# Placing decays, softplus, attention matmuls and the recurrence's banks anew in a two-layer sequence kernel

**Profiler page.** How to read it: one execution, slowest core, us unless ns; L and a number is a source line. 1 busy time by engine, 2 the same in 40 slices (tenths; PEclk the granted TensorE clock), 3 DMA queues, 4 the chain that set the end, 5 groups by cost and what they waited for, 6 DMA issues and landing times.

```text
span 3318.9 us, 30820 instructions
## 1 busy us (share of the span) xinstructions
PE 2623.6 (79%) x7208; PEld 1313.7 (40%) x7208; DVE 1966.8 (59%) x6585; ACT 1439.5 (43%) x4660; POOL 1037.4 (31%) x913
## 2 busy tenths in 40 slices
PE   3767784479886888688887888688878997699598
PEld 1222542244433343344334343443434444444344
DVE  4766785367755667467656676557656454444422
ACT  3232433245543555445544554445543444344333
POOL 4744454025431344144332354135332000200200
PEclk7587556568985899679886898679876997598688
DMA  3131331013220322123220232113210211011021
GB/s 109 61 87 46 105 109 51 0 45 92 76 70 23 89 80 73 33 63 86 82 59 22 86 87 63 30 53 91 68 55 22 67 55 42 17 60 61 19 77 54
DMA packets 111779, 204.71 MB, mean 62 GB/s; under 512 B 14801, under 2 KB 24424, under 8 KB 111596
## 3 DMA queue, kind: packets, MB, share of 16 engines
q1 hardware_dynamic: 111596, 202.75, 20.7%
HBM read 195.36 MB, written 7.34 MB: 61 GB/s over the span
## 4 chain that ended last, share of the span: by engine, by line
PE 41%; DVE 28%; ACT 15%; issue 7%; POOL 1%; DVEq 0%; POOLq 0%; ACTq 0%
PE p_hid L647 8%; DVE state L1192 7%; PE p_gates L900 7%; PE p_misc L657 4%; ACT cell_t L914 4%; DVE cell L930 3%; DVE add_c L927 3%; DVE weighed L1201 2%; PE p_acc L657 2%; PE p_misc L355 2%; DVE p_gates L924 2%; PE p_hid L583 2%; DVE hist L933 2%; DVE terms L809 2%; ACT cand L911 1%
## 5 line engine op out<-in xcount | busy, mean ns | idle before, releaser
L900 PEld LDWEIGHTS p_gates<-hist,w_hh 22*128 22x128 f32 x2048 | 383.0, 231 | 1236.7 <-DVE hist L933 1073.3
L900 PE MATMUL p_gates<-hist,w_hh 22*128 22x4 f32 x2048 | 468.8, 297 | 485.8 <-DVE hist L933 469.8
L647 PE MATMUL p_hid<-xhat,w 128*128 128x512 f32 x1024 | 612.8, 684 | 1.1 <-ACT hid L705 0.7
L924 DVE SCALAR_TENSOR_TENSOR p_gates<-p_gates,cell 20x4 f32<-20x4 f32 x1024 | 170.7, 167 | 636.4 <-ACT p_gates L910 618.0
L914 ACT ACTIVATE cell_t<-cell 20x4 f32<-20x4 f32 x1024 | 207.7, 203 | 728.4 <-DVE cell L930 728.4
L705 ACT ACTIVATE hid<-p_hid,b1f 128x512 f32<-128x512 f32 x512 | 351.6, 687 | 291.7 <-PE p_misc L657 200.5
L1130 POOL TENSOR_TENSOR drive<-du,rows 128x512 f32<-128x512 f32 x256 | 445.3, 1740 | 67.8 <-DVE state L1192 50.5
L389 POOL TENSOR_TENSOR n_rstd<-n_var,minus_half 128x4 f32<-128x4 f32 x56 | 61.9, 1105 | 1269.5 <-DVE n_var L377 1269.5
L1192 DVE TENSOR_TENSOR_SCAN state<-decay,drive 128x512 f32<-128x512 f32 x256 | 404.9, 1582 | 28.2 <-POOL drive L1134 16.9
L1149 POOL TENSOR_TENSOR y<-y,weighed 128x512 f32<-128x512 f32 x192 | 242.4, 1262 | 573.4 <-DVE weighed L1201 573.0
L933 DVE SCALAR_TENSOR_TENSOR hist<-p_gates,cell_t 20x4 f32<-20x4 f32 x1024 | 162.7, 159 | 275.5 <-ACT cell_t L914 275.5
(11 more groups left out here) (208 smaller groups left out, 3329.0 us busy)
## 6 DMA issues: line engine op xcount, KB each, us to landing
rows<-rows_dram SPq DMA_DIRECT2D x128, 512.0 KB, 5.1
w<-w_dram SPq DMA_DIRECT2D x128, 256.0 KB, 2.7
w<-in_w2T SPq DMA_DIRECT2D x128, 256.0 KB, 2.7
comb_b<-comb_dram SPq DMA_DIRECT2D x64, 512.0 KB, 4.6
rows<-comb_dram SPq DMA_DIRECT2D x128, 128.0 KB, 2.9
w<-in_w1T SPq DMA_DIRECT2D x16, 256.0 KB, 2.6
w_dram<-w SPq DMA_DIRECT2D x16, 256.0 KB, 2.0
out_xT<-result SPq DMA_DIRECT2D x8, 256.0 KB, 2.6
```

The lines of the kernel that those rows point to most:

```text
L647: nc.tensor.matmul(p_hid[:, v % 2, :], w1[:, v // FB, (v % FB) * P:(v % FB + 1) * P], xhat[:, :], start=True, stop=True).then_inc(g_h, 1)
L900: nc.tensor.matmul(p_gates[:, :, t:t + 1], w_hh[:, :], hist[:, :, t:t + 1], start=False, stop=False, skip_group_check=True).then_inc(gates ...
L924: nc.vector.scalar_tensor_tensor(out=gate(32), in0=gate(32), scalar=1.0, in1=cell[32:32 + PE_, :], op0=ALU.add, op1=ALU.mult).then_inc(kee ...
```

**Starting point.**

- median of 3 runs: 3310.76 us (3310.53 to 3321.73)
- profiled execution: time, span: 3320.64 us, 3318.9 us
- TensorE matmul busy: 2623.6 us (79%), 7208 instructions
- TensorE weight load busy: 1313.7 us (40%)
- VectorE busy: 1966.8 us (59%)
- ScalarE busy: 1439.5 us (43%)
- GpSimd busy: 1037.4 us (31%)
- mean granted TensorE clock: 0.777
- chain that ended last: TensorE 41%, VectorE 28%, ScalarE 15%, issue 7%

**Task.**

```python
# layer 0, sequence block: a selective scan over t with 16 states for each of 256 channels
delta = softplus(dt_raw * W_dt[:, 0] + b_dt)
h = exp(delta_t * A) * h + delta_t * b_t * u_t ; y_t = sum_s(h * c_t)
out = (y + xd * D) * silu(z) @ W_out.T
# layer 0, experts: 16 routed experts (top 2) of width 64, and a gated shared one of width 352
# layer 1, sequence block: an LSTM of width 20 over t, then positional attention
g = xg_t + h @ W_hh.T ; i, f, gg, o = split(g)
c = sigmoid(f) * c + sigmoid(i) * tanh(gg) ; h = sigmoid(o) * tanh(c)
mu_t = w0 * mu_(t-1) + w1 / s + w2 * (t + 1) / s        # w from relu(h @ W_mu.T)
w = exp(-(rel - mu)**2 / (2 sigma**2)), causal, divided by its norm ; context = w @ x
# layer 1, experts: 4 MoE layers in a row, 4 experts each (top 2) of width 512, exact gelu
```

**Patch.** The table of decay slots loses steps 4 and 21 and puts two decays into each of steps 0 to 2; behind the last Gelu of a MoE layer ScalarE is told to load the Exp table (for chunks that have a scan beside them, not after the last layer). Softplus of the next chunk starts as soon as `pre` is done, in the tail, and goes on from slot 0 of the next period, spread over 13 steps in place of 9 from slot 6 on. Two PSUM banks alternate between the LSTM's gates and layer 0's accumulator, so the input matmul of the next chunk is issued at the end of layer 0 and no longer at the start of a period. The LSTM's history has two buffers, and the copies at the end of a chunk are gone. Attention matmuls of earlier blocks come two slots sooner, layer 0 starts at slot 4 beside layer 1, and the addition of `x3` comes at step `v` = 4 of the last MoE layer. The semaphores' and loads' changes that follow from this are left out below.

```diff
@@ -113,8 +113,7 @@
 
     w_ih = sbuf("w_ih", [P, P])
     w_hh = sbuf("w_hh", [PE_ + 2, P])
-    hist = sbuf("hist", [PE_ + 2, B, CH + 1])
-    hprev = sbuf("hprev", [PE_ + 2, B, CH])
+    hist = sbuf("hist", [PE_ + 2, 2, B, CH])
     cand = sbuf("cand", [32, B])
     add_c = sbuf("add_c", [64, B])
     cell = sbuf("cell", [64, B])
@@ -170,13 +169,14 @@
     x3 = sbuf("x3", [P, CT])
     result = sbuf("result", [P, CT])
 
-    p_gates = psum("p_gates", [P, B, CH])
+    p_turn = [psum(f"p_turn{k}", [P, CT]) for k in range(2)]
     p_hid = psum("p_hid", [P, 2, CT])
     p_acc1 = psum("p_acc1", [P, CT])
     p_misc1 = psum("p_misc1", [P, CT])
     p_gate = psum("p_gate", [P, CT])
     p_up = psum("p_up", [P, CT])
-    p_acc0 = psum("p_acc0", [P, CT])
+    gate_bank = lambda i: p_turn[i % 2].rearrange("p (b t) -> p b t", b=B)
+    acc0_bank = lambda q: p_turn[q % 2]
 
     class Norm:
 
...
@@ -471,11 +470,13 @@
             yield
             if u:
                 pe.wait_ge(hidw_done, n)
-                nc.tensor.matmul(p_acc0[:, :], w_down[:, u - 1, :], hid0w[:, (u - 1) % 2, :],
+                if u == 1 and q > 1:
+                    pe.wait_ge(h_done, (q - 1) * CH)
+                nc.tensor.matmul(acc0_bank(q)[:, :], w_down[:, u - 1, :], hid0w[:, (u - 1) % 2, :],
                                  start=(u == 1), stop=False).then_inc(down_done, 1)
             yield
         pe.wait_ge(hidw_done, (q + 1) * U0)
-        nc.tensor.matmul(p_acc0[:, :], w_down[:, U0 - 1, :], hid0w[:, (U0 - 1) % 2, :],
+        nc.tensor.matmul(acc0_bank(q)[:, :], w_down[:, U0 - 1, :], hid0w[:, (U0 - 1) % 2, :],
                          start=False, stop=True).then_inc(down_done, 1)
         yield
         yield from norm_pe(n0, 2 * q + 1, res0[:, :], (n0.src_ready, q + 1))
@@ -483,6 +484,12 @@
         for j in range(B):
             mm = nc.tensor.transpose(p_up[:, j * P:(j + 1) * P], tile(x2, j), ident[:, :])
         mm.then_inc(xt_done, 1)
+        yield
+        if q == 0:
+            pe.wait_ge(loaded, 11 * 16)
+        pe.wait_ge(n0.src_ready, q + 1)
+        nc.tensor.matmul(gate_bank(q), w_ih[:, :], x2[:, :].rearrange("p (b t) -> p b t", b=B),
+                         start=True, stop=False, skip_group_check=True).then_inc(in_gates, 1)
 
     def layer0_act(q):
         act = nc.scalar
...
@@ -580,9 +587,9 @@
         for g in range(4):
             if g >= 2:
                 pe.wait_ge(mup_taken, q * 4 + (g - 1))
-            nc.tensor.matmul(p_hid[:, g % 2, :], w_mub[:, g, :], hprev[:, :, :], start=True, stop=True).then_inc(mup_done, 1)
-            yield
-        for _ in range(6):
+            nc.tensor.matmul(p_hid[:, g % 2, :], w_mub[:, g, :], hist[:, q % 2, :, :], start=True, stop=True).then_inc(mup_done, 1)
+            yield
+        for _ in range(4):
             yield
         pe.wait_ge(xt_ready, q + 1)
         pe.wait_ge(esig_done, q + 1)
@@ -704,6 +713,8 @@
                         act.wait_ge(g_y, n * UN + v - 1)
                     nc.scalar.activation(hid1[:, v % 2, :], p_hid[:, v % 2, :], ACT.Gelu,
                                          bias=b1f[:, l * UN + v:l * UN + v + 1]).then_inc(g_gelu, 1)
+                    if v == UN - 1 and l < L - 1 and q + 3 < NCH:
+                        act.preload_act_table(ACT.Exp)
                 yield
         yield from norm_act(n1, q * NL + L)
 
@@ -816,7 +827,10 @@
                 if e:
                     dve.wait_ge(g_summed, m)
                 done = e == E1 - 1
-                nc.vector.tensor_tensor(xl[:, (l + 1) % 2, :] if done else part[:, :], part[:, :] if e else src,
+                first = part[:, :] if l == L - 1 else src
+                if e == 0 and l == L - 1:
+                    dve.wait_ge(g_x, q + 1)
+                nc.vector.tensor_tensor(xl[:, (l + 1) % 2, :] if done else part[:, :], part[:, :] if e else first,
                                         terms[:, e % 2, :], ALU.add).then_inc(n1.src_ready if done else g_summed, 1)
                 if done:
                     dve.sem_inc(g_summed, 1)
@@ -829,10 +843,8 @@
                 if v == UN + 1:
                     weigh(E1 - 1)
                     add(E1 - 1)
-                if l == L - 1 and v == 2 * FB + 3:
-                    dve.wait_ge(g_summed, n * E1 + 1)
-                    nc.vector.tensor_tensor(part[:, :], part[:, :], x3[:, :], ALU.add).then_inc(g_x, 1)
-                    dve.wait_ge(g_x, q + 1)
+                if l == L - 1 and v == 4:
+                    nc.vector.tensor_tensor(part[:, :], src, x3[:, :], ALU.add).then_inc(g_x, 1)
                 yield
         if not isinstance(q, int) or q:
             dve.wait_ge(stored, q * 16)
@@ -885,19 +897,12 @@
 
     def lstm_pe(i):
         pe = nc.tensor
-        pe.wait_ge(n0.out_done, 2 * i + 2)
-        if not isinstance(i, int) or i:
-            pe.wait_ge(h_carried, i + 2)
-            pe.wait_ge(cand_done, i * CH)
-            pe.wait_ge(act_done, i * CH)
-        else:
-            pe.wait_ge(h_carried, 2)
-        nc.tensor.matmul(p_gates[:, :, :], w_ih[:, :], x2[:, :].rearrange("p (b t) -> p b t", b=B),
-                         start=True, stop=False, skip_group_check=True).then_inc(in_gates, 1)
+        pe.wait_ge(h_ready, 2)
         for t in range(CH):
-            if t:
+            if i or t:
                 pe.wait_ge(h_done, i * CH + t)
-            nc.tensor.matmul(p_gates[:, :, t:t + 1], w_hh[:, :], hist[:, :, t:t + 1],
+            before = hist[:, i % 2, :, t - 1:t] if t else hist[:, 1 - i % 2, :, CH - 1:CH]
+            nc.tensor.matmul(gate_bank(i)[:, :, t:t + 1], w_hh[:, :], before,
                              start=False, stop=False, skip_group_check=True).then_inc(gates_done, 1)
             yield
 
...
@@ -930,15 +935,12 @@
             nc.vector.scalar_tensor_tensor(out=cell[32:32 + PE_, :], in0=gate(32), scalar=0.5,
                                            in1=add_c[32:32 + PE_, :], op0=ALU.mult, op1=ALU.add).then_inc(cell_done, 1)
             dve.wait_ge(cell_tanh, n + 1)
-            nc.vector.scalar_tensor_tensor(out=hist[0:PE_, :, t + 1:t + 2], in0=p_gates[64:64 + PE_, :, t:t + 1],
+            if t == 0 and i > 1:
+                dve.wait_ge(mup_done, 4 * (i - 1))
+            nc.vector.scalar_tensor_tensor(out=hist[0:PE_, i % 2, :, t:t + 1], in0=gate_bank(i)[64:64 + PE_, :, t:t + 1],
                                            scalar=1.0, in1=cell_t[64:64 + PE_, :].rearrange("p (b o) -> p b o", o=1),
                                            op0=ALU.add, op1=ALU.mult).then_inc(h_done, 1)
             yield
-        dve.wait_ge(h_done, (i + 1) * CH)
-        if not isinstance(i, int) or i:
-            dve.wait_ge(mup_done, 4 * i)
-        nc.vector.tensor_copy(hprev[0:PE_, :, :], hist[0:PE_, :, 1:CH + 1]).then_inc(h_saved, 1)
-        nc.vector.tensor_copy(hist[0:PE_, :, 0:1], hist[0:PE_, :, CH:CH + 1]).then_inc(h_carried, 1)
 
 
 
@@ -1051,25 +1053,26 @@
         n = u * S + s_
         eng.wait_ge(rows_loaded[n % ROWS], 16 * (n // ROWS + 1))
 
-    SOFT = 9
+    SOFT = 13
 
     def mamba_soft_act(u):
         act = nc.scalar
         for j in range(NB):
             act.wait_ge(dt_abs, u * NB + j + 1)
             nc.scalar.activation(t_abs[:, j, :], t_abs[:, j, :], ACT.Exp, scale=-1.0).then_inc(soft_exp, 1)
+            yield
         yield
         yield
         for j in range(NB):
             act.wait_ge(soft_step, u * NB + j + 1)
             nc.scalar.activation(t_abs[:, j, :], t_abs[:, j, :], ACT.Ln, bias=1.0).then_inc(soft_ln, 1)
-        yield
-        for _ in range(4):
+        act.preload_act_table(ACT.Exp)
+        for _ in range(6):
             yield
         act.wait_ge(kc_arg, (u + 1) * NB)
         nc.scalar.activation(kc[:, :, :, :], kc[:, :, :, :], ACT.Exp).then_inc(kc_exp, 1)
-        yield
-        yield
+        for _ in range(3):
+            yield
 
     def mamba_soft_dve(u):
         dve = nc.vector
@@ -1080,35 +1083,37 @@
             dve.wait_ge(soft_inc, u * NB + j + 1)
             nc.vector.scalar_tensor_tensor(out=t_inc[:, j, :], in0=t_inc[:, j, :], scalar=-1.0, in1=t_abs[:, j, :],
                                            op0=ALU.add, op1=ALU.subtract).then_inc(soft_step, 1)
+            yield
         yield
         yield
         yield
         for j in range(NB):
             dve.wait_ge(soft_fixed, u * NB + j + 1)
             nc.vector.tensor_tensor(flat(delta[:, j, :, :]), flat(delta[:, j, :, :]), t_abs[:, j, :], ALU.add).then_inc(delta_done, 1)
+            yield
             dve.wait_ge(delta_done, u * NB + j + 1)
             nc.vector.tensor_tensor(du[:, j, :], flat(delta[:, j, :, :]), xd[:, j, :], ALU.mult).then_inc(du_done, 1)
             yield
-        yield
-        yield
-        yield
+        for _ in range(3):
+            yield
 
     def mamba_soft_pool(u):
         pool = nc.gpsimd
-        for _ in range(3):
+        for _ in range(5):
             yield
         for j in range(NB):
```

(47 more changed lines are left out.)

**Forecast.** The prediction took the recurrence to bound the kernel where the change acts most often. Loads 51, turn 12, and softplus with attention 12 made 75 us less, so 3236 us, between 3195 and 3275.

**Effect.** The edit saved 5.1% of the run time.

The changed kernel takes 3147.07 us (median of 4 runs, 3143.24 to 3151.31) against 3316.24 us beside it: a ratio of 0.949 (0.9462 to 0.9518), 169 us less. The forecast was 75 us less.

The account below looks back on a forecast made before the run.

Parts of the forecast that it names:

- largest term: In the 20 layers of five periods, 40 table loads of 1.283 us leave ScalarE, nearly all on the chain: 51 us.
- The bunched decays: In steps 0 to 2, two decays each cost both 0.72 us on the chain: 20 x 1.44 us, the slower case.
- The turn: At seven turns, copies vanish and the input matmul moves to layer 0's end: at most 17 us, 12 taken.
- Softplus: Begins in the bare steps before the turn, over more steps; with the attention's earlier blocks guessed at 12 us.
- Layer 0 four steps later: Layer 0 runs past the last recurrence step and is drained alone at each turn, about 10 us a period.

**Why the forecast fell short by half.**

**The main cause.** The kernel got 169 us faster (3316.24 to 3147.07 us) above all because 40 table loads of ScalarE are gone, and each had cost about twice its own 1.28 us: once as a hold of the recurrence, once more through TensorE's clock. With just these 40 loads put back into the changed kernel, every decay left in its new place, it took 3245.67 us: 98.6 us for 51.3 us of loads. The forecast priced them at 51 us, their own time alone, and had no term for the matmuls behind a load that run at half clock. This is the step that failed: its largest term was too small by 47 us.

**Where the second half sits.** The step times of the 20 layers, as a mean per layer in us, with the part at half clock behind the slash:

| steps of a layer | before | after | after, loads put back | before, gaps filled |
|---|---|---|---|---|
| 0 to 3 | 11.94 / 3.79 | 13.17 / 4.64 | 13.45 / 5.23 | 11.81 / 3.22 |
| 4 to 6 (the loads) | 12.20 / 5.96 | 8.41 / 2.81 | 10.77 / 3.51 | 11.75 / 4.02 |
| 7 to 12 | 16.78 / 5.49 | 14.12 / 0.00 | 16.32 / 4.77 | 14.61 / 0.31 |
| 13 to 22 | 24.95 / 0.40 | 24.53 / 1.02 | 24.51 / 1.28 | 24.91 / 0.37 |

Steps 7 to 12 hold no load and their own work is the same in all four kernels, but for one addition in the last layer. Yet they take 16.3 to 16.8 us behind loads whose gaps are left empty, with some 5 us of it at half clock, and 14.1 us, none of it at half clock, where the loads are gone. Putting the loads back costs 2.36 us where they stand, nearly their own 2.57 us, and 2.20 us behind them. While ScalarE loads, the recurrence stands. In the kernel before TensorE then idles 1.2 and 1.9 us, its granted clock falls to 0.5, which is the 1.2 GHz of its two levels, and a matmul of 512 columns takes 2.08 us in place of 1.12.

**That it is the clock** and no hidden part of a load is shown by the kernel before with all its loads kept and three unread matmuls put into each layer's gaps: work was added and the time fell from 3316.02 to 3278.05 us, with steps 7 to 12 down to 14.61 us and half clock in the 20 layers down from 313 to 158 us. The Trainium skill, "TensorE: Matmul & The Clock Gate", Part 1, says of the clock that "the default state is throttled, and activity releases the throttle"; the trace agrees, with a granted clock of 0.76 in 14 us behind these gaps and 1.00 where they were filled. The Trainium skill, "ScalarE: Activation LUTs", section "What ACT_TABLE_LOAD costs", gives a load 1283 ns, as measured here, and a drain of about 1380 ns more, 2.66 us a switch, which for 40 switches would be 106 us, an estimate close to the measured 98.6. This case's trace doesn't bear the drain out: the first of two loads in a row starts 0.02 us behind the copy ahead of it, the second 1.29 us later, and the next activation 0.02 us behind that one's end; the second price falls on TensorE.

**The bunched decays, forecast as a risk.** The forecast counted nothing for the decay moved out of the loads' place, and feared 1.44 us a layer for two decays in each of steps 0 to 2. Steps 0 to 3 did get 1.23 us longer a layer. This is paid from the gain: the decays' steps and the Exp load alone, put into the kernel before, took 78 us off and not 98.6. The trace of that run shows why: steps 4 to 12 got 5.73 us shorter a layer, more than the 4.56 us that the loads cost there when put back and the 0.72 us of the decay that left these steps, but the bunched decays' steps 0 to 3 got 1.41 us longer, 28 us over the 20 layers. So the loads were worth no less in the kernel before.

**The turn, forecast at 12 us.** Two banks, two history buffers and the input matmul at layer 0's end alone took 25 us off (3316.02 to 3290.82 us). 17.4 us of it is seven turns of 4.38 us that became 1.89 us, as the chain had shown; the other 8 us were not sized apart. The forecast took a third off because the matmul still runs. Whether it is free where it went, in the tails, isn't shown: the tails of periods 1 to 5 got 6.7 us longer there, and the MoE layers ahead of them 7.3 us shorter.

**Softplus, forecast within 12 us with the attention.** Those 12 us were a guess without a row. Softplus's earlier place is worth nothing: begun at step 4 of its own period, still spread over 13 steps, it left the time of the changed kernel at 3146.07 us against 3147.07. It made steps 4 to 9 cheaper by 24 us over five periods, and the steps that it moved to, and those behind it, took that back; two of the changed kernel's turns take 4.73 and 2.18 us, where with softplus in its own period all seven take 1.89. That the bare steps of the tail would hide it was the wrong step of this term.

**Layer 0 four steps later, forecast only as a danger.** The fear was that it would run past the recurrence and cost 10 us a period. It doesn't run past it: in periods 1 to 6 its last matmul is issued at step 119 or 120 of 128. The other way round: with layer 0 begun at step 0 the changed kernel took 3170.41 us, 23 us more. The later start did cost 21 us in the tails of periods 1 to 5, but it saved 15 us in steps 4 to 9 (94.8 to 79.7 us), 6 in steps 0 to 3, 10 in those periods' layers and 13 in the layers of periods 6 and 7. That its first norm and the attention's first matmuls no longer stand in each other's way would fit the first two (of those 94.8 us, 90.4 are at half clock); it is argued, not shown.

**What stays open.** The loads, the turn and layer 0's start, each tried alone, make 98.6 + 25 + 23 = 147 us of 169. With the 78 us that the decays' steps and the Exp load took off together, the price of the bunched decays included, in place of the 98.6, they make 126 us. So between 22 and 43 us were not isolated; softplus spread over 13 steps, the earlier attention matmuls and the earlier addition of `x3` were not tried alone, and the parts' effects on each other may be in it.

**What to carry to other kernels.**

Price a stall of another engine on the path of a TensorE-heavy stretch by two rows: its own duration, and how long the matmuls behind it run at the lower clock in the trace. If matmuls of one shape show two durations a factor of two apart, look for the gaps ahead of the slow ones: taking their cause away paid twice here, and filling them with matmuls tells whether the clock is the reason. Group functions of one table on ScalarE and check in the groups of instructions that no load sits between an asked-for load and its first use.

**What the runs showed of the hardware that wasn't expected.**

- Three unread matmuls a layer, 60 in all, made the kernel 38 us faster (ratio 0.9882), because the granted clock stayed up behind them: it fell in steps 7 to 12 of 4 of the 20 layers, and of 19 before.
- Gaps of 1.2 and 1.9 us, 1.4 us apart, were followed by half clock for the next expert matmuls (2.08 for 1.12 us); with 0.20 us left of the second gap the clock held at 1.00.
- Table loads queue without a gap: 1499.46 and 1500.75 us, 1.28 us each, the next activation at 1502.05 us.
